# A post-norm transformer layer in one kernel: the HBM scratch holds q and k stacked, features first and heads second, and each stack is one transfer

### What is the reference?

```python
def attention(x, wq, wk, wv, wo):            # 16 heads of 16 features, causal
    q, k, v = heads(x @ wq), heads(x @ wk), heads(x @ wv)
    q, k = rope(q), rope(k)                  # pairs of neighbouring features are turned
    scores = where(causal, q @ k.T / sqrt(16), -inf)
    return join(softmax(scores) @ v) @ wo

def ffn(x, k0, k1, k2, s0, s1, s2):          # boolean weights, taken as +1 and -1
    h = relu(s0 * (concat([x, -x]) @ pm(k0))) * 2
    h = relu(s1 * (h @ pm(k1))) * 2
    return s2 * (h @ pm(k2))

x = layernorm(x + attention(x, ...))
x = layernorm(x + ffn(x, ...))
```

### What was edited?

The scratch now holds, for each half of 8 heads, q or k, and each group of 4 heads, all six rows of parts as they are stacked (64 rows of 1024 values each), with the feature as the outer and the head as the inner index. A store writes them with six transfers instead of one: three runs of rows of parts for each half, where q's runs are different parts and k's repeat one part (a broadcast source); 1.5 MB instead of 768 KB. A stack is then one transfer of 768 KB for q and one for k, in which each of 96 partitions takes 8 KB that are contiguous in the scratch. So that features come first on the partitions, the columns of wq and wk are reordered on the host, the rows of the cosine and sine tables follow them, and the shuffle that swaps neighbouring features swaps partitions 4 apart. The values that are awaited on the semaphores follow the number of transfers.

```diff
--- before.py
+++ after.py
@@ -38,9 +38,10 @@
 EPS = 1e-5
 LOWEST = -3.0e38
 SCALE = float(HD) ** -0.5
-Q_PARTS = (0, 1, 2, 0, 1, 0)
-K_PARTS = (0, 0, 0, 1, 1, 2)
-KR = HD * len(Q_PARTS)
+Q_RUNS = ((0, 3, 0), (3, 2, 0), (5, 1, 0))
+K_RUNS = ((0, 3, 0), (3, 2, 1), (5, 1, 2))
+KR = HD * 6
+STORED = 16 * 2 * len(Q_RUNS)
 KM = KR + 3
 W1_SCALE = 1.0 / 16
 
@@ -275,7 +276,7 @@
 
         def stacked_value(b, g):
 
-            return b * 384 + 192 * (1 + (g == 3)) if STACK_OF[g] == 0 else b * 192 + 192
+            return b * 64 + 32 * (1 + (g == 3)) if STACK_OF[g] == 0 else b * 32 + 32
 
         block = ctx.enter_context(nc.Block())
 
@@ -303,12 +304,17 @@
 
                 sp.wait_ge(parts_done, b * 4 + n + 1)
                 sp.sem_inc(sp_passed, 1)
-                sp.dma_start(scratch[n // 2, n % 2].rearrange("r p n -> p r n"), parts[:, n % 2, :, :])\
-                    .then_inc(stored[n % 2], 16)
+                for half in range(2):
+                    rows = parts[half * HG * HD:(half + 1) * HG * HD, n % 2, :, :]
+                    for r, m, part in (Q_RUNS, K_RUNS)[n % 2]:
+                        src = rows[:, part:part + m, :] if n % 2 == 0 else \
+                            rows[:, part, :].unsqueeze(1).to_broadcast([HG * HD, m, S])
+                        sp.dma_start(scratch[n // 2, n % 2, half, r:r + m].rearrange("r p n -> p r n"), src)\
+                            .then_inc(stored[n % 2], 16)
 
             def stack(b, g):
 
-                c, row, buf = g // 2, (g % 2) * HG * HD, STACK_OF[g]
+                c, half, buf = g // 2, g % 2, STACK_OF[g]
 
                 if g == 3:
                     sp.wait_ge(st_mm, b * 72 + 18)
@@ -316,13 +322,13 @@
                 elif not first(b):
                     sp.wait_ge(st_mm, b * 72)
                     sp.sem_inc(sp_passed, 1)
-                for qk, st, parts_of in ((0, q_st, Q_PARTS), (1, k_st, K_PARTS)):
-                    if row == 0:
-                        sp.wait_ge(stored[qk], b * 32 + 16 * c + 16)
+                for qk, st in ((0, q_st), (1, k_st)):
+                    if half == 0:
+                        sp.wait_ge(stored[qk], b * 2 * STORED + STORED * c + STORED)
                         sp.sem_inc(sp_passed, 1)
-                    for r in range(len(Q_PARTS)):
-                        src = scratch[c, qk, parts_of[r], row:row + HG * HD, :].rearrange("(j d) n -> d j n", d=HD)
-                        sp.dma_start(st[r * HD:(r + 1) * HD, buf, :, :], src).then_inc(stacked[buf], 16)
+                    sp.dma_start(st[0:KR, buf, :, :].rearrange("p j n -> p (j n)"),
+                                 scratch[c, qk, half].rearrange("r (d j) n -> (r d) (j n)", j=HG))\
+                        .then_inc(stacked[buf], 16)
 
             def max_rows(b, g):
                 sp.wait_ge(m_split, b * 4 + g + 1)
@@ -736,7 +742,7 @@
             def round_part(b, n, part):
 
                 if part == 0:
-                    act.wait_ge(stored[n % 2], b * 32 + 16)
+                    act.wait_ge(stored[n % 2], b * 2 * STORED + STORED)
                     act.wait_ge(turned_done, b * 4 + n + 1)
                     act.activation(parts[:, n % 2, 0, :], turned, ACT.Copy).then_inc(hi_done, 1)
                 else:
@@ -904,7 +910,7 @@
         @block.vector
         def _(dve):
             dumps = [0]
-            SWAP = [i ^ 1 for i in range(32)]
+            SWAP = [i ^ HG for i in range(32)]
 
             def rope(b, n):
 
@@ -926,7 +932,7 @@
                     return
 
                 if not first(b):
-                    dve.wait_ge(stored[n % 2], b * 32)
+                    dve.wait_ge(stored[n % 2], b * 2 * STORED)
                 dve.wait_ge(turned_done, b * 4 + n + 1)
                 dve.tensor_copy(parts[:, n % 2, 0, :], turned).then_inc(hi_done, 1)
                 yield
@@ -1189,7 +1195,7 @@
 
     inv = (np.float32(1.0) / np.float32(10000.0) ** (np.arange(0, HD, 2, dtype=np.float32) / np.float32(HD)))
     ang = (np.arange(S, dtype=np.float32)[None, :] * inv.astype(np.float32)[:, None]).astype(np.float32)
-    row = np.arange(P) % HD
+    row = np.arange(P) // HG % HD
     a = ang[row // 2]
     sign = np.where(row % 2 == 0, -1.0, 1.0)[:, None]
     return np.cos(a.astype(np.float64)).astype(np.float32), (np.sin(a.astype(np.float64)) * sign).astype(np.float32)
@@ -1200,12 +1206,16 @@
     import concourse.bacc as bacc
     from concourse.bass_utils import run_bass_kernel_spmd
 
+    def feature_major(w):
+        w = np.asarray(w)
+        return np.ascontiguousarray(w.reshape(D, G, HG, HD).transpose(0, 1, 3, 2).reshape(D, D))
+
     cos, sin = rope_tables()
     row, col = np.arange(P)[:, None], np.arange(P)[None, :]
     arrays = {
         "x": np.ascontiguousarray(L0_attn_x),
-        "wq": np.ascontiguousarray(L0_attn_wq),
-        "wk": np.ascontiguousarray(L0_attn_wk),
+        "wq": feature_major(L0_attn_wq),
+        "wk": feature_major(L0_attn_wk),
         "wv": np.ascontiguousarray(L0_attn_wv),
         "wo": np.ascontiguousarray(L0_attn_wo),
         "k0": np.ascontiguousarray(L0_ffn_k0),
@@ -1223,7 +1233,7 @@
     ins = [nc.dram_tensor(f"in_{n}", a.shape, mybir.dt.from_np(a.dtype), kind="ExternalInput").ap()
            for n, a in arrays.items()]
     out = nc.dram_tensor("out", (B, S, D), F32, kind="ExternalOutput").ap()
-    scratch = nc.dram_tensor("scratch", (2, 2, 3, P, S), BF16).ap()
+    scratch = nc.dram_tensor("scratch", (2, 2, 2, 6, HG * HD, S), BF16).ap()
     build(nc, *ins, out, scratch)
     r = run_bass_kernel_spmd(nc, [{f"in_{n}": a for n, a in arrays.items()}], core_ids=[0])
     return r.results[0]["out"]
```

### What does the profiler show before the change?

The page is one execution under the profiler, slowest core; times in us unless marked ns, Lnnn a source line. Parts: engine busy times, 40 slices in busy tenths (PEclk is TensorE's granted clock), DMA queues, the critical chain, the costliest instruction groups (busy, mean ns, idle before and its releaser), DMA issues.

```text
span 2009.5 us, 32394 instructions
## 1 busy us (share of the span) xinstructions
PE 1895.3 (94%) x12320; PEld 924.1 (46%) x12320; DVE 1424.0 (71%) x4350; ACT 853.5 (42%) x996; POOL 372.8 (19%) x366
## 2 busy tenths in 40 slices
PE   5699999999999999999999999999999999999898
PEld 3243545435553455434454354543555335553444
DVE  4776589765887569864898658976598766987244
ACT  1355422663226622466225642166422663236621
POOL 4211320221201311112211122022220221211100
PEclk9599999999999999999999999999999999999999
DMA  5720512205302053022232041320530204302000
GB/s 155 126 33 2 95 42 54 44 2 95 85 12 44 17 79 85 23 33 55 57 77 46 2 89 38 64 43 2 95 70 27 44 17 79 64 12 44 1 1 22
DMA packets 69802, 99.23 MB, mean 49 GB/s; under 512 B 13328, under 2 KB 32528, under 8 KB 69648
## 3 DMA queue, kind: packets, MB, share of 16 engines
q1 hardware_dynamic: 69648, 97.16, 24.2%
HBM read 62.79 MB, written 33.55 MB: 48 GB/s over the span
## 4 chain that ended last, share of the span: by engine, by line
PE 73%; DVE 11%; issue 5%; DMA 4%; ACT 4%; SPq 2%; POOL 1%; POOLq 0%; DVEq 0%; ACTq 0%
PE psum L475 17%; PE psum L571 12%; PE psum L524 11%; PE psum L546 10%; PE psum L464 6%; PE psum L491 5%; PE psum L429 4%; PE psum L382 3%; DMA k_st<-scratch 3%; DVE mx L1022 3%; ACT region L759 3%; PE psum L406 3%; SPq L325 2%; PE psum L673 2%; DVE mx L1018 2%
## 5 line engine op out<-in xcount | busy, mean ns | idle before, releaser
L759 ACT ACTIVATE region<-psum 128x1024 f32<-128x1024 f32 x576 | 559.9, 1022 | 337.1 <-PE psum L546 334.4
L1022 DVE TENSOR_REDUCE mx<-psum 128x1 f32<-128x512 f32 (+2 forms) x1120 | 579.0, 526 | 136.2 <-PE psum L524 124.7
L475 PE MATMUL psum<-region,w 128*128 128x512 f16 x2048 | 519.9, 378 | 0.0
L524 PE MATMUL psum<-k_st,q_st 96*128 96x512 bf16 (+3 forms) x1536 | 450.5, 338 | 52.4 <-DMA k_st<-scratch 28.5
L752 ACT ACTIVATE region<-psum 128x512 f16<-128x512 f32 x256 | 152.9, 597 | 557.2 <-PE psum L475 445.0
L546 PE MATMUL psum<-q_st,k_st 99*128 99x512 bf16 (+3 forms) x1536 | 325.2, 333 | 16.0 <-DMA q_st<-m_parts 9.0
L571 PE MATMUL psum<-region,v_all 128*32 128x256 f32 (+3 forms) x4096 | 336.0, 420 | 0.0
L864 POOL TENSOR_SCALAR_AFFINE_SELECT region<-region 128x512 f32<-128x512 f32 x256 | 170.0, 683 | 830.0 <-ACT region L759 830.0
L524 PEld LDWEIGHTS psum<-k_st,q_st 96*128 96x128 bf16 x1536 | 138.3, 98 | 338.8 <-DVE mx L1026 65.9
L475 PEld LDWEIGHTS psum<-region,w 128*128 128x128 f16 x2048 | 195.2, 97 | 213.3
L1026 DVE CUSTOM_DVE_ANT_0 dump<-psum,tri_sb 128x128 bf16<-128x128 f32 x896 | 235.6, 281 | 0.0
(11 more groups left out here) (80 smaller groups left out, 1326.0 us busy)
## 6 DMA issues: line engine op xcount, KB each, us to landing
scratch<-parts SPq DMA_DIRECT2D x32, 768.0 KB, 4.4
q_st<-scratch SPq DMA_DIRECT2D x192, 128.0 KB, 5.3
k_st<-scratch SPq DMA_DIRECT2D x192, 128.0 KB, 7.2
x_in<-in_x SPq DMA_DIRECT2D x8, 1024.0 KB, 10.0
out<-y SPq DMA_DIRECT2D x16, 512.0 KB, 3.0
q_st<-m_parts SPq DMA_DIRECT2D x96, 8.0 KB, 1.9
region<-in_k SPq DMA_DIRECT2D x1, 1024.0 KB, 10.7
cos_sb<-in_cos SPq DMA_DIRECT2D x1, 512.0 KB, 5.8
```

Of the source, the lines that this page charges most:

```text
L475: mm = pe.matmul(psum[:, q, :], w1[:, c, o * P:(o + 1) * P], a[:, c, :], start=(c == 0 and i == 0), stop=(c == 7 and i == 1), skip_group_c ...
L524: mm = pe.matmul(psum[:, mx_bank(b, e), col:col + end - a], q_st[0:KR, buf, j, t * P:(t + 1) * P], k_st[0:KR, buf, j, a:end], start=True, ...
L759: act.activation(probs[:, U % RING, 2 * h:2 * h + 2, :], psum[:, 2 * h:2 * h + 2, :], ACT.Exp, scale=SCALE).then_inc(exp_done, 1)
L1022: op = dve.tensor_reduce(mx[:, g % 2, j, t, a // BANK:a // BANK + 1], psum[:, bank, col:col + wide], AX.X, ALU.max)
```

### What were the times without the change?

| | |
|---|---|
| median of three runs | 2016.61 us (2014.46 to 2023.15) |
| the profiled execution | 2011.59 us, span 2009.5 us |
| mean granted clock of TensorE | 0.973 |
| busy: TensorE, VectorE, ScalarE, GpSimd | 94%, 71%, 42%, 19% of the span |
| moved by DMA | 99.23 MB; 16 engines busy 24.2% for the queue of SyncE |
| transfers HBM scratch to q_st and k_st | 192 and 192, 128 KB each |
| transfers parts to HBM scratch | 32, 768 KB each |

### Did it help?

The kernel now needs 1.7% less time.

The changed kernel takes 1985.08 us (median of four runs, 1984.94 to 1985.3) where the kernel before takes 2018.31 us beside it (2014.46 to 2023.15): a ratio of 0.983, 95% interval 0.981 to 0.986. It is faster, by more than the range allowed. The profiled executions have spans of 2009.5 and 1983.5 us, 26.0 apart. This account is of these 26 us; the medians differ by 33, because all four timed runs of the kernel before were longer than its profiled one (2011.59 us).

The account below looks back on a forecast made before the run. TensorE sets the pace, with seven waits for stacks bound by their transfers. 15 (wait) + 5 (clock) - 6 (VectorE, ScalarE) + 3 (start) = 17 us, called 15: 2002 us, range 1990 to 2013.

Parts of the forecast that it names:

- the side that it named as likelier: Whole kernel: faster by over 0.5% given 0.66, within 0.27, slower 0.07.
- The wait: TensorE before a batch's last group of heads: stack lands in 8 us for 12.1, seven 2.2 us waits go, 15 us.
- The clock: Granted clock 0.90 in the 13 us after the wait; without the gap perhaps 1 us more returns each time, 5 us.
- What VectorE and ScalarE catch up in a wait: In TensorE's gap at the stack these two engines catch up; losing the gap takes back about 6 us.
- 2 us for new waits: Sum of 17 us lowered to 15, as part of the removed wait may turn into another.
- What makes the stack faster: Group-3 stack: two transfers to 96 partitions, 8 KB a row, should near 300 GB/s: 8 us for 12.1.
- The start: First store and stack: k store some 8 us instead of 4.5, k stack 4 to 5 instead of 11.5; gains 3 us.

### Why the kernel became faster, and by twice what was predicted

The prediction was 2002 us, in a range of 1990 to 2013. The measured 1985.08 us lie outside it, on the side that it named as likelier.

**The main cause.** In each of the seven steady batches TensorE waited for the stack of the last group of heads, 15.6 us in all; the stack now lands before it is wanted and the waits are gone. After six of the seven waits TensorE's granted clock had also fallen to half (from 2.4 to 1.2 GHz) for some microseconds, and that cost nearly as much again, 13.4 us. Together that is the 29.0 us by which the seven batches became shorter in the profiled executions. The first batch gave 3.3 us back. With nothing altered in the changed kernel but that this stack is issued three steps of the second scores later, waits of 26.5 us in all cost 44.9 us, and the kernel took 2031.33 us.

**The wait, forecast as 15 us of gain: right in its size.** It was 15.6 us, read from the trace of before, and no stack of the seven is waited for after. The margin was thinner than the forecast had it: the stack was to need 8 us and needs 9.1, landing at 623.7 us where TensorE took up the score that reads it at about 624.9. Issued 2.3 us later it was waited for again, 6.9 us in all, and the kernel took 1995.2 us.

**The clock, forecast as 5 us: this step failed; it is 13.4 us.** The forecast took one stack and the mean clock of 0.90 over 13 us behind it, and called the loss "perhaps 1 us more" each time, 5 us in all, where its own figures give 0.10 x 13 = 1.3 us each and 9 us for seven. That stack was one of the mildest. From 624 to 632 us the mean is 0.79, a loss of 1.7 us; behind the waits of the batches at 864 and 1584 us it is 0.50 in a whole stretch of 4 us and 3.4 us are lost each time. Read at all seven waits, the trace of before gives 0 after the first, 1.7 after four and 3.4 after two, 13.6 in all, which is the 13.4 of the sum above; a table of stretches around each of the seven waits would have shown it. The Trainium skill, in "TensorE: Matmul & The Clock Gate", section "Part 1: The HAM clock gate", says that the gate has two levels, half and full, and that full speed is what activity earns and idleness loses. This trace agrees: the falls read 0.50 where a stretch lies wholly inside one, and each begins in or right after a wait of TensorE. But not each wait brings one: six waits of 0.6 to 1.1 us brought none, seven of 3.7 to 4.0 us brought seven, and of the seven of 1.7 to 3.4 us before the change one of 2.4 us brought none. Nor did the waits of up to 1.7 us for VectorE's x in these batches. A wait of 2.5 us for the row maxima in the last batch brought one both before and after the change and none in the kernel with the stack issued three steps later.

**What VectorE and ScalarE catch up in a wait, forecast to take back 6 us, and 2 us for new waits: this step failed; it is nothing that can be seen.** The forecast gave no working for the 6 us. Over the seven batches TensorE's idle time fell by 15.5 us, as much as the waits for the stack (15.6), so no other wait grew or shrank by much, and its busy time fell by 13.5 us, as much as the clock cost (13.6 from the stretches). Its waits for VectorE and ScalarE are the same over the span: 9.8, 6.5, 5.4 and 6.1 us after, 9.8, 6.3, 5.4 and 5.9 before. The two engines follow TensorE here; what they gain on it while it stands is, as these waits are read, time in which they would wait for it anyway. Nor do longer waits change that: in the kernel with the stack issued three steps later TensorE's idle time grew by 26.4 us for waits of 26.5. Its busy time grew by 18.5 us, where the falls of the clock add up to 20.5 us more than in the changed kernel (22.2 and 1.7), so there a fall cost a little less than the lost clock says.

**What makes the stack faster, forecast as 96 partitions and rows of 8 KB together: half of it was right.** From first issue to last landing the 1.5 MB of a stack took:

| | rows of 2 KB | rows of 8 KB |
|---|---|---|
| transfers to 16 partitions, twelve | 12.1 us (before) | 13.3 us |
| transfers to 96 partitions | at most 7.6 us (eight) | 9.1 us (after, two) |

The width does it, at either length of row. The long rows go with a slower stack, at either width, but in neither pair do they differ alone: at 16 partitions the order of the scratch differs too, at 96 the number of transfers. The number of issues isn't the cause: before the change twelve issues end 5.5 us after the first, long before the landing, and eight wide transfers are not slower than two. The Trainium skill, in "SBUF — State Buffer", section "Door 1: The DMA port swizzle", says that the rate depends on how many of SBUF's ports the partitions of a transfer reach, and that 16 partitions reach few of them. By that rule the narrow transfers would be the slow ones whatever their rows, and the runs agree (12.1 and 13.3 us against at most 7.6 and 9.1). Why the kernels with long rows need 1.2 and at least 1.5 us more stays open.

**The start, forecast as 3 us of gain: wrong in sign, 3.3 us of loss.** The store of k is now six transfers with twice the bytes. The chain of the kernel after (start, us, what): the last part of the store of k, the k stack behind it, and later the transfer of the row maxima:

```profile
44.42 4.31 DMA scratch<-parts
48.80 8.07 DMA k_st<-scratch
...
89.71 7.88 DMA q_st<-m_parts
```

The last of the six issues starts at 44.4 us, where the one of before started at 39.8, and the last part lands at 48.7 us instead of 44.2, 8.8 us after the first issue and near the forecast 8. The k stack behind it takes 8.1 us where the forecast had 4 to 5: the q stack, issued at 46.0 instead of 40.2 behind the six stores, is still being moved beside it. The first score starts at 56.9 us, 1.2 later than before. The stores of the second half push the third stack back (its q transfer is issued at 83.7 us instead of 76.9) and the load of the next x by 3.3 us (87.0 instead of 83.7), and the row maxima, 24 KB that are queued behind them, take 7.9 us to land instead of 6.3. TensorE gets them at 97.7 us, 2.8 later than before. In this stretch its clock is at half in both kernels; it is full again from about 107.5 us before and from about 111 us after, and over the first batch 34.1 us of full speed are lost after and 32.4 before. This is read from the two traces; no run has the longer stores alone. The kernel with transfers to 96 partitions and rows of 2 KB has the same stores and still its first output projection at 235.6 us, as early as the kernel before. Its faster stacks give back only a part (the first score starts at 56.0 us and the row maxima arrive at 96.0, 0.3 and 1.1 later than before); the rest is its clock, of which the first batch loses 29.0 us instead of 32.4.

**What stays open.** The medians lie 33 us apart and the profiled executions 26. The runs of the kernel before spread over 8.7 us and those of the changed kernel over 0.4. Clock drops of two sizes behind seven waits could do that, but only one execution of the kernel before has a trace, so it isn't shown. The mean clocks of seven further runs of it point that way and no more: the longest, 2017.67 us, has 0.972, the other six, 2013.08 to 2016.36 us, have 0.973 to 0.975. It matters for the forecast: 26 us off the 2016.61 us from which it started would be 1990.6 us, just inside its range, so the failed steps account for 26 us of gain in place of 15, and it is this unexplained rest that puts the time outside the range. Against the median of the seven further runs, 2014.45 us, the gain is 29.4 us.

### What carries over to other kernels?

A wait of TensorE of some 2 us has two prices, its own length and the half clock that may follow it; read the granted clock in fine stretches behind every such wait before a gain is summed, as one wait can be milder than the rest. Where engines follow TensorE, taking the wait away is worth the whole of both. To make a transfer land sooner, spread each one over many partitions first, and test longer rows and fewer transfers apart, since here they did not help.

### What did the hardware show that was not expected?

- The kernels with rows of 8 KB were slower than those with rows of 2 KB for the same bytes: 13.3 against 12.1 us at 16 partitions (from a scratch in another order), 9.1 (two transfers) against at most 7.6 us (eight) at 96.
- Waits of about the same length bring drops of different size: waits of 3.7 to 4.0 us cost 1.7 us of full speed once and 3.4 us six times, those of 1.7 to 3.4 us nothing, 1.7 or 3.4. The longest of the latter, 3.4 us, cost 1.7, and one of 2.2 us cost 3.4.
- Two kernels that differ only in when a 1.5 MB load is issued, by one and by three steps of work, took 1995.2 and 2031.33 us: the waits grew by 19.6 us, the seven batches by 35.1.
